# Negative maxima as two rows of one product of 98 rows, from the third group on

### Which function is being tuned?

```python
attn_in = tanh(einsum('bsd,da->bsa', hidden, W1) + b1)
scores  = einsum('bsa,a->bs', attn_in, v)
mask    = where(pt == 0, l <= j, where(pt == 1, l >= j, l != j))   # pt: one of three types per batch row
masked_scores = where(mask, scores[:, None, :], -1e30)
p       = softmax(masked_scores, axis=-1)
pooled  = einsum('bjl,bld->bjd', p, hidden) / cnt
...                                                                # gate, top 512 per expert, layernorm, fc1, gelu, fc2
out     = x + pooled.at[flat_idx].add(o)
```

### What does the change do?

The host adds an input, `selector`: the 96 selector rows of `cb`, each of the 32 columns repeated 128 times, 96 x 4096 in bfloat16 (768 KB). It is loaded into the first 96 rows of `rows`, a view of `hT`, which is first written by the experts. When `parts_m` is complete, SyncE copies its two halves, 32 x 128 each, into rows 96 and 97 of `rows`, as one line of 4096 elements each. `parts` gains two rows of ones. For groups 0 and 1 all stays; from group 2 (`OLD`) on, one product of 98 rows, `parts` against 512 columns of `rows`, stands in place of the product of 96 rows and the four of 64 rows. TensorE waits for both loads ahead of group 2.

```diff
+ROWS = 3 * B + 2
+OLD = 2
...
-        parts = sb("parts", [3 * B, S], BF16)
+        parts = sb("parts", [ROWS, S], BF16)
...
+        rows = hT[:].rearrange("p u c k -> p (u c k)").bitcast(BF16)[0:ROWS, 0:TOK]
...
             for c in range(NC):
                 sp.dma_start(xa[:, c * CB:(c + 1) * CB, X0:X0 + D],
                              x[c * CB:(c + 1) * CB].rearrange("b s d -> s b d")).then_inc(x_in[c], 16)
+                if c == 0:
+                    sp.dma_start(rows[0:3 * B, :], selector).then_inc(selector_in, 16)
...
             sp.dma_start(b2t[:].rearrange("p e d -> p (e d)"),
                          b2s.rearrange("(o e) d -> o (e d)", o=1).to_broadcast([P, E * D])).then_inc(b2_in, 16)
+            sp.wait_ge(parts_ready, 2)
+            for i in range(2):
+                sp.dma_start(rows[3 * B + i:3 * B + i + 1, :],
+                             parts_m[i * B:(i + 1) * B, :]).then_inc(rows_in, 16)
...
+            dve.memset(parts[3 * B:ROWS, :], 1.0)
...
-                pe.matmul(ps_arg[u][:, :], parts[:],
-                          sel[:, g * G:(g + 1) * G, None].to_broadcast([3 * B, G, S]),
-                          start=True, stop=False, skip_group_check=True)
-                for k in range(G):
-                    b = g * G + k
-                    pe.matmul(ps_arg[u][:, k * S:(k + 1) * S], sel[0:2 * B, b:b + 1].to_broadcast([2 * B, S]),
-                              parts_m[:], start=False, stop=False, skip_group_check=True)
+                if g < OLD:
+                    pe.matmul(ps_arg[u][:, :], parts[0:3 * B, :],
+                              sel[:, g * G:(g + 1) * G, None].to_broadcast([3 * B, G, S]),
+                              start=True, stop=False, skip_group_check=True)
+                    for k in range(G):
+                        b = g * G + k
+                        pe.matmul(ps_arg[u][:, k * S:(k + 1) * S], sel[0:2 * B, b:b + 1].to_broadcast([2 * B, S]),
+                                  parts_m[:], start=False, stop=False, skip_group_check=True)
+                else:
+                    if g == OLD:
+                        pe.wait_ge(selector_in, 16)
+                        pe.wait_ge(rows_in, 32)
+                    pe.matmul(ps_arg[u][:, :], parts[:], rows[:, g * G * S:(g + 1) * G * S],
+                              start=True, stop=False, skip_group_check=True)
                 pe.matmul(ps_arg[u][:, :], cb[:, NEGI_:NEGI_ + P],
                           masked[:, g * G:(g + 1) * G, :].rearrange("p b s -> p (b s)"),
                           start=False, stop=True, skip_group_check=True).then_inc(arg_mm, 1)
```

More of the change, by code:

```diff
@@ L64, with build @@
 CW = SHIFT_ + 3
+ROWS = 3 * B + 2
+OLD = 2
 H = 2
-def build(nc, x, xT, params, codes, consts, itok, fc1T, fc2T, b2s, out):
+def build(nc, x, xT, params, codes, consts, selector, itok, fc1T, fc2T, b2s, out):
     table = nc.dram_tensor("gather_table", [TOK, RW2], F32, kind="Internal").ap()
@@ L198, in build @@
         score_mm = sem("score_mm")
+        selector_in = sem("selector_in")
+        rows_in = sem("rows_in")
         parts_ready = sem("parts_ready")
@@ L954 @@
         "consts": c,
+        "selector": np.ascontiguousarray(np.repeat(c[0:3 * B, SEL_:SEL_ + B], S, axis=1)),
         "itok": np.ascontiguousarray(itok_B_0_2),
```

### Where does the old version spend its time?

The page is one execution under the profiler, slowest core; times in us unless marked ns, Lnnn a source line. Parts: engine busy times, 40 slices in busy tenths (PEclk is TensorE's granted clock), DMA queues, the critical chain, the costliest instruction groups (busy, mean ns, idle before and its releaser), DMA issues.

```text
span 172.9 us, 2466 instructions
## 1 busy us (share of the span) xinstructions
PE 122.8 (71%) x746; PEld 87.5 (51%) x751; DVE 85.9 (50%) x330; ACT 52.6 (30%) x141; POOL 101.3 (59%) x90
## 2 busy tenths in 40 slices
PE   7796999512227879898999999981991995748000
PEld 2242677401113368788948596751861865737000
DVE  1597266778787899669283443504304304140000
ACT  3032476468786000023033516140060060313000
POOL 4000076764134008777777787877878878784860
PEclk9999999955555795579969999999799699987955
DMA  3999979999940402336314364553444434333240
GB/s 91 377 325 294 439 300 265 265 269 240 169 131 4 131 2 63 98 95 169 112 60 146 61 97 109 88 91 98 40 76 112 34 80 45 65 45 30 16 43 2
DMA packets 25562, 22.37 MB, mean 129 GB/s; under 512 B 1808, under 2 KB 22160, under 8 KB 25424
## 3 DMA queue, kind: packets, MB, share of 16 engines
q1 hardware_dynamic: 19520, 15.67, 32.6%
q0 software_dynamic: 5696, 6.46, 21.7%
q10 hardware_dynamic: 336, 0.12, 0.3%
HBM read 13.69 MB, written 8.55 MB: 129 GB/s over the span
## 4 chain that ended last, share of the span: by engine, by line
POOL 36%; issue 19%; PE 18%; DMA 10%; DVE 9%; ACT 2%; ACTq 1%; POOLq 1%; DVEq 0%; SPq 0%
POOL out L322 21%; POOL zg L312 14%; DMA zg<-gather_table,idx 5%; DMA xTs<-in_xT 3%; PE quad L696 3%; PE pair L760 2%; DMA out<-xTs,idx 2%; PE quad L760 2%; ACT junk L391 2%; PE bank L746 2%; PE pair L785 1%; PE bank L748 1%; DVE pick L533 1%; PE pair L782 1%; PE quad L703 1%
## 5 line engine op out<-in xcount | busy, mean ns | idle before, releaser
L322 POOL DMA_INDIRECT out<-xTs,idx x32 | 49.0, 1530 | 11.5 <-issue 9.1
L312 POOL DMA_INDIRECT zg<-gather_table,idx x32 | 32.6, 1018 | 18.9 <-DVE idx L596 9.5
L405 ACT ACTIVATE hT<-quad,pf 128x512 f32<-128x512 f32 x28 | 18.9, 688 | 68.2 <-PE quad L841 68.1
L854 PEld LDWEIGHTS bank<-w2t,hT 128*128 128x128 f32 x256 | 33.9, 209 | 3.2 <-issue 2.9
L841 PE MATMUL quad<-yT,w1t 128*128 128x512 f32 (+1 forms) x80 | 33.6, 571 | 1.6 <-DVE yT L617 0.8
L854 PE MATMUL bank<-w2t,hT 128*128 128x128 f32 (+1 forms) x256 | 34.4, 292 | 0.0
L841 PEld LDWEIGHTS quad<-yT,w1t 128*128 128x128 f32 x80 | 16.9, 223 | 12.7 <-issue 11.5
L288 POOL TENSOR_TENSOR pg<-xa,pg 128x512 f32<-128x512 f32 x8 | 9.4, 1182 | 22.6 <-DVE pg L508 22.6
L609 DVE TENSOR_SCALAR zn<-zg 128x128 f32<-128x128 f32 x32 | 9.2, 357 | 26.9 <-DMA zg<-gather_table,idx 26.9
L626 DVE TENSOR_TENSOR osum<-bank,b2t 128x256 f32<-128x256 f32 x16 | 6.7, 422 | 20.4 <-PE bank L854 20.4
L827 PE MATMUL pair<-pf,zn 128*128 128x128 f32 x32 | 6.5, 322 | 13.2 <-DVE zn L609 13.2
(11 more groups left out here) (137 smaller groups left out, 169.8 us busy)
## 6 DMA issues: line engine op xcount, KB each, us to landing
gather_table<-pg SPq DMA_DIRECT2D x4, 552.0 KB, 6.2
xTs<-in_xT SPq DMA_DIRECT2D x8, 256.0 KB, 5.4
xa<-in_x SPq DMA_DIRECT2D x4, 512.0 KB, 7.8
w1t<-in_fc1T SPq DMA_DIRECT2D x8, 256.0 KB, 3.1
w2t<-in_fc2T SPq DMA_DIRECT2D x1, 2048.0 KB, 9.5
out<-pg SPq DMA_DIRECT2D x4, 512.0 KB, 4.3
gather_table<-pg SPq DMA_DIRECT2D x4, 512.0 KB, 6.9
b2t<-in_b2s SPq DMA_DIRECT2D x1, 512.0 KB, 11.4
```

Source lines behind the costliest of these rows:

```text
L312: pool.indirect_dma_start(zg[:, e % RING, j, :], None, table, bass.IndirectOffsetOnAxis(ap=idx[:, e, j:j + 1], axis=0)).then_inc({0: gathe ...
L322: pool.indirect_dma_start(out, bass.IndirectOffsetOnAxis(ap=idx[:, e, j:j + 1], axis=0), o[:, e, j, :], None, compute_op=ALU.add if e else ...
L405: act.activation(hT[:, u, c, :], ps_f[c], ACT.Gelu_apprx_tanh, bias=pf[:, bass.ds(e * FC + (B1S_ + c), 1)]).then_inc(gelu_ready, 1)
L854: mm = pe.matmul(ps_o[h][:, j * D:(j + 1) * D], hT[:, u, c, t * P:(t + 1) * P], w2t[:, bass.ds(e, 1), c, :].rearrange("p o d -> p (o d)"), ...
```

### What were the times without the change?

| what | value |
|---|---|
| time, median of 3 runs | 175.92 us (175.76 to 176.01) |
| profiled execution, its own time | 174.68 us |
| its span in the profile | 172.9 us |
| TensorE busy (products) | 122.8 us, 71% |
| TensorE busy (weight loads) | 87.5 us, 51% |
| VectorE / ScalarE / GpSimd busy | 85.9 / 52.6 / 101.3 us |
| chain that ended last | GpSimd 36%, issue 19%, TensorE 18%, DMA 10%, VectorE 9% |
| queue of SyncE | 19520 packets, 15.67 MB |
| granted TensorE clock, tenths, slices 1 to 13 of 4.3 us | 9 9 9 9 9 9 9 9 5 5 5 5 5 |

### What was predicted before the run?

The prediction took TensorE's chain of products to set the pace: +9.3 us of wait - 2.0 us saved = +7.3 us, with perhaps 1 to 2 us more for a lowered clock. It expected 184.3 us, range 180.5 to 188.

### What happened to the run time?

Change in run time: +4.9%.

The changed kernel takes 183.75 us (median of 4 runs, 183.08 to 184.94), the kernel before beside it 175.84 us (4 runs, 175.58 to 176.01). The ratio is 1.0491 with a 95% interval of 1.0431 to 1.0552: slower by about 8 us. The profiled execution took 183.08 us with a span of 181.3 us, against a span of 172.9 us before.

The account below looks back on a forecast made before the run.

Parts of the forecast that it names:

- TensorE sets the pace between 17 and 31 us: Group stage: TensorE's products form the chain of waits, 1.81 us a group; ScalarE, VectorE and GpSimd have under 1.5 us.
- The products dropped save 0.33 us a group, 2.0 us: From the third group on: four products dropped from each of six groups, 6 x 0.33 = 2.0 us off TensorE's chain.
- The copies are issued at 17.07 us, when the maxima are ready: Ahead of the third group: SyncE can issue the two small copies only once the maxima are ready, at 17.07 us.
- The queue is served in order, so the copies land behind b2t: SyncE's queue of weights: the copies come behind the 512 KB of b2t, which landed at 26.8 us before the change.
- The selector, 768 KB issued ahead of the weights, pushes everything back by 2 to 3.6 us: Same queue: the selector delays all behind it by about 2 to 3.6 us; third group near 29.5 us, range 28 to 31.
- A lowered clock costs another 1 to 2 us: After some 9 us idle, TensorE's clock is at about half; the first two groups may cost another 1 to 2 us.
- The sum: On TensorE's chain: third group 9.3 us later, 2.0 us saved, +7.3 us in all, before the possible clock cost.
- The way to the other side: Copies do not queue behind the weights, land near 20.9 us; saving remains but for 0.7 us, 174.6 us; faster 0.08.

### Why was the prediction right?

The main cause of the loss is a new wait: from the third group on TensorE needs 8 KB that SyncE had issued behind all the weights, and they landed at 29.5 us for a stage that would have gone on at 20.2 us. With the same copies issued ahead of the weights in the same queue the kernel took 176.1 us, 1.0034 times (0.9978 to 1.0089) the kernel before; with the wait kept and the old products put back, 186.9 us, above the 184.9 us of the changed kernel beside it.

Point by point:

- TensorE sets the pace between 17 and 31 us, and the other engines keep up: right. With the clock at full the groups of the changed kernel follow one another every 1.38 us. ScalarE is by then close to that pace: from 34 to 40 us it was busy for 5.79 of 6.00 us, TensorE for 6.00.
- The products dropped save 0.33 us a group, 2.0 us: too small. A group fell from 1.81 to 1.38 us, 0.43 us, since the mask's product behind them also went from 0.32 to 0.22 us on the chain. From the start of the third group to the end of the last pooling on the chain (that of the seventh group; the prediction has it release the final division, but the eighth's runs after it) the stage took 10.86 us before and 8.43 us with the new products at full clock: 2.4 us. With the maxima of these groups left out and no copies to wait for, the kernel ran at 0.9836 (0.9750 to 0.9922) of the time before, so the saving itself is real.
- The copies are issued at 17.07 us, when the maxima are ready: this step failed. They were issued at 19.29 and 19.92 us, because SyncE itself was behind: issuing the last chunk of the tokens `xa` took 5.05 us, from 10.96 us on, and the weights w1t and w2t and the biases b2t were issued only then. It cost nothing in the sum, because the copies landed behind b2t all the same.
- The queue is served in order, so the copies land behind b2t: right. They landed 0.35 us behind it, and 0.3 to 0.4 us behind it in the three other traces with this order: with products without use to keep TensorE at work, with the wait and the old products, and with the changed kernel run again. The Trainium skill, page "DMA: Bandwidth & Descriptors", section "Queues, rings and completion order", says that each DMA engine consumes the descriptors of a ring in their order, while a later one may still finish its write before an earlier one. The 0.35 us agree with the first part; copies that land ahead of b2t were seen in none of these four traces.
- The selector, 768 KB issued ahead of the weights, pushes everything back by 2 to 3.6 us: right at the low end, 2.3 us by b2t's landing. The third group was put at 29.5 us and started at 29.59 us.
- A lowered clock costs another 1 to 2 us: right, 1.9 us by the traces. The granted clock fell to half during the 9.5 us without work, and the first two poolings took 1.84 and 1.08 us; when 42 products without use kept TensorE at work for all but the last 1.87 us of the wait, the clock stayed at full and they took 0.94 us. The Trainium skill, page "TensorE: Matmul & The Clock Gate", section "Part 1: The HAM clock gate (the "warmup" mystery)", puts it as "the default state is throttled, and activity releases the throttle". These two runs agree with that; the falls of the clock told in the last section fit it less well.
- The sum: 9.4 us later, 2.4 us saved, 1.9 us of clock, 8.9 us together, which is what the chain shows at the start of the selection. The 8.4 us that were forecast were 9.3 us later and 2.0 us saved, which leaves 1.1 us for the clock. The rise was 8.4 us between the two profiled executions, as 0.5 us went behind the last gathers, for which the prediction had no term; between the medians it was 7.9 us. So the path and the wait were right to 0.1 us, while a saving too small by 0.4 us, a clock term too small by 0.8 us and the 0.5 us at the end offset each other by luck.
- The way to the other side, copies that land in about 3 us and leave a gain: not seen even where the copies were moved. Issued ahead of the weights the last one took 3.98 us, issued into ScalarE's queue 4.87 us, and both times the third group started at 23 us. The clock fell then too, the stage took 10.10 us in both traces where 8.43 us are possible at full clock, and the selection started 2.4 and 2.2 us later than in the kernel before.

### What carries over to other kernels?

A small transfer costs what stands ahead of it in its queue: here 8 KB took 9.5 us to land behind the weights and 4.0 us when issued ahead of them. Before a stage is made to depend on one, read when the transfers issued just before it land, and put it ahead of those that are needed later. Work out the break-even first: here 2.4 us of products could pay for a third group at 22.6 us at the latest (20.2 + 2.4), and that only at full clock; the copies landed at 23.0 and 23.2 us in the two other places tried. A wait of TensorE can cost more than its length, as its clock may fall: here 1.9 us on top of 9.4, and still 1.7 us (10.10 - 8.43) on top of 3 us.

### What was not expected of the hardware?

The issue of a transfer can itself take long. SyncE's issue of one load took 0.43 us as a rule, but that of the last chunk of `xa` 5.05 us in the changed kernel, behind the selector; in the kernel before the longest of `xa` took 3.24 us. The loads that follow in the program wait for that: w2t was issued at 18.34 us in place of 14.91 us. What holds the issue up was not tried.

The half clock also came without the wait. In the run without copies and without the maxima of the later groups TensorE worked without a gap from 17.61 us on, and yet the granted clock was at 0.50 from 20 to 23 us; the idle time ahead of 17.61 us was 1.39 us. In the run with the wait and the old products the first pooling, ahead of the wait, was already slow: it took 2.08 us from 19.39 us on, where the kernel before took 1.18 us from 18.98 us on. Its idle time at that place was 1.39 us too; the kernel before had 1.38 us there and kept full clock. Where the copies were issued ahead of the weights, the clock was still near full when work resumed (0.96 from 23 to 24 us) and fell to 0.50 only then, from 24 us on. What makes the difference was not tried.
